# First attention layer: the biases as one row added by TensorE, and the normalised rows by VectorE

### What is the reference?

```python
q = hidden_state @ Wq + bq
k = encoder_hidden_state @ Wk + bk
v = encoder_hidden_state @ Wv + bv          # 8 groups of 8 columns, each read by 4 of 32 heads
...
attn = jax.nn.softmax(scores, axis=-1)
out = jnp.einsum('bkgls,bksd->bkgld', attn, v)
out = out.transpose(0, 3, 1, 2, 4).reshape(b, l, H)
out = out @ Wo + bo
x = out + hidden_state
mu = jnp.mean(x, axis=-1, keepdims=True)
var = jnp.var(x, axis=-1, keepdims=True)
return (x - mu) * jax.lax.rsqrt(var + EPS) * gamma + beta
```

### Which lines change?

- The value bias and the output bias become one row, (value bias @ Wo + output bias), made once in PSUM by TensorE, split by VectorE into a rounded high and a rounded low part, and added in each projection by two matmuls with an identity matrix as the stationary side.
- GpSimd's sum of x and the output bias (bias0) goes; VectorE adds the projection straight to x.
- ScalarE's normalisation (normed0) goes; VectorE writes (y - mean) * root itself.
- TensorE turns the finished rows (with gamma and beta) from xr rather than the normalised rows, after GpSimd has written them, and ScalarE copies both column blocks in one instruction; the turned heads too are copied in one.
- The heads are divided in one VectorE instruction, with Wo's rows and the value bias in another order on the host.
- The lists of steps of all engines are reordered, and some waits with them.

```diff
--- before.py
+++ after.py
@@ -216,7 +216,8 @@
...
         aoT0 = sb("aoT0", [P, KT, P], where=l0)
-        xb0 = [sb(f"xb0_{t}", [P, D], where=l0) for t in range(2)]
+        rows0_parts = [sb(f"row0_{n}", [P, D], F32R, where=l0) for n in ("high", "low")]
+        ident0 = sb("ident0", [P, P], F32R, where=l0)
         y0 = [sb(f"y0_{t}", [P, D], where=l0) for t in range(2)]
...
@@ -335,8 +336,8 @@
...
-        ppe = Steps(sem, "prep_pe", ["k0", "v0", "v1a", "v1b"])
-        pdv = Steps(sem, "prep_dve", ["ones", "b0", "k0", "k0_rest", "v0", "m1"])
+        ppe = Steps(sem, "prep_pe", ["k0", "v0", "row", "v1a", "v1b"])
+        pdv = Steps(sem, "prep_dve", ["ones", "b0", "k0", "k0_rest", "v0", "row_sum", "row_high", "row", "m1"])
         act_v1 = sem("prep_act_ctx_values")
...
@@ -350,10 +351,10 @@
...
         E0 = tallies("l0_pe", own_pe, q=1, scores=QT_B, turned_a=4, turned_b=4, values=4, heads=4, heads_turned=2, projected=2, normed_turned=2)
-        A0 = tallies("l0_act", own_act, q_high=1, heads_out=4, weights=4, high=4, heads_turned=2, normed_turned=2, normalised=2)
+        A0 = tallies("l0_act", own_act, q_high=1, heads_out=4, weights=4, high=4, heads_turned=2, normed_turned=2)
         D0t = tallies("l0_dve", own_dve, q_low=1, masked=4, maxima=4, inverse=2, heads=2, sums=2, stats=2,
                       mean=2, eps=2, normed=2)
-        G0s = tallies("l0_pool", own_pool, k_high=1, k_low=1, shifted=4, root=2, scaled=2, rows=2, bias=2)
+        G0s = tallies("l0_pool", own_pool, k_high=1, k_low=1, shifted=4, root=2, scaled=2, rows=2)
...
@@ -488,7 +489,7 @@
...
-        SLOT_FIRST = ("e1 0A1 C0 C1 U U 0o0 0R0 C2 U U 0N0 C3 c0 U U 0H1 U U K k 0P1 U U U U 0Y1 C4 U U C5 U U 0o1 0R1 C6 U U "
+        SLOT_FIRST = ("e1 0A1 0o0 C0 C1 U U C2 U U 0N0 C3 c0 U U 0H1 U U K k 0P1 U U U U 0Y1 C4 U U C5 U U 0o1 C6 U U "
                       "C7 c1 U U 0N1 U U U U Q q U U U U W w U U U U M m").split()
...
@@ -735,28 +736,48 @@
...
             def normed_turned0(i, c):
-                wait(A0["normalised"], i, c)
-                if c == 0 and i + 2 < B:
-                    wait(D0t["q_low"], i + 2)
-                elif (i, c) == (B - 2, 0):
-                    wait(A1["k"], 0)
+                wait(G0s["rows"], i, c)
+                if (i, c) == (B - 1, 0):
+                    wait(A0["normed_turned"], B - 2, 1)
+                elif (i, c) == (B - 3, 1):
+                    wait(A1["q"], 0)
+                elif c == 0 or i == B - 1:
+                    wait(D0t["sums"], i, 1)
+                else:
+                    wait(D0t["sums"], i + 1, 0)
                 for kt in range(KT):
-                    last = tr(ps[:, 7, kt * P:(kt + 1) * P], xn0[c][:, kt * P:(kt + 1) * P], ident)
+                    last = tr(ps[:, 7, kt * P:(kt + 1) * P], xr[:, QT_B * i + c, kt * P:(kt + 1) * P], ident)
                 last.then_inc(E0["normed_turned"].sem, 1)
...
             def heads_turned0(i, c):
                 wait(D0t["heads"], i, c)
-                wait(A0["normed_turned"], i, c - 1)
-                if i == c == 0:
-                    wait(D0t["q_low"], 1)
+                if c == 0:
+                    if i:
+                        wait(A0["normed_turned"], i - 1, 0)
+                    else:
+                        pe.wait_ge(pdv.sem, pdv.now(0, "row"))
+                elif i + 2 < B:
+                    wait(D0t["q_low"], i + 2)
+                elif i == B - 2:
+                    wait(A1["k"], 0)
+                else:
+                    wait(A0["normed_turned"], i, 0)
                 for kt in range(KT):
...
+            def bias_row0():
+                wait(D0t["q_low"], 1)
+                for kt in range(KT):
+                    last = mm(ps[:, 7, 0:D], pvec("L0_bv", kt).broadcast_to([P, P]), wt(w0, W0, "wo")[:, kt, :], start=kt == 0, stop=kt == KT - 1)
+                last.then_inc(ppe.sem, ppe.did("row"))
+
             def projected0(i, c):
                 wait(A0["heads_turned"], i, c)
+                for part in range(2):
+                    mm(ps[:, 7, 0:D], ident0[:, :], rows0_parts[part][:, :], start=part == 0, stop=False)
                 for kt in range(KT):
-                    last = mm(ps[:, 7, 0:D], aoT0[:, kt, :], wt(w0, W0, "wo")[:, kt, :], start=kt == 0, stop=kt == KT - 1)
+                    last = mm(ps[:, 7, 0:D], aoT0[:, kt, :], wt(w0, W0, "wo")[:, kt, :], start=False, stop=kt == KT - 1)
                 last.then_inc(E0["projected"].sem, 1)
...
@@ -784,13 +805,15 @@
...
-            for step, i, k in steps0("T1 N-2 S2 V1 H-1 P-1 B0 T2 B1 V2 S3 N-1 T3 B2 H0 V3 P0 T4 Q2 B3 V4"):
+            for step, i, k in steps0("T1 S2 V1 H-1 P-1 B0 T2 B1 N-2 V2 S3 T3 B2 H0 V3 P0 T4 N-1 B3 Q2 V4"):
                 if step == "Q":
...
                         pe.wait_ge(dma_xT, 16)
+                    elif i == 2:
+                        wait(D0t["sums"], 0, 0)
                     elif i:
-                        wait(D0t["sums"], i - 2, 0)
+                        wait(A0["normed_turned"], i - 3, 1)
                     queries0(i)
...
@@ -802,6 +825,8 @@
...
                     turn0(i, k)
+                    if i == 0 and k == 1:
+                        bias_row0()
                     if i == B - 1 and k == 0:
...
@@ -817,6 +842,7 @@
...
                         wait(A1["q"], 0)
+                        wait(A0["normed_turned"], B - 3, 1)
                         project1(0, "k", 7)
...
@@ -1326,27 +1352,16 @@
...
-            def normed0(i, c):
-                wait(D0t["normed"], i, c)
-                wait(E0["normed_turned"], i, c - 2)
-                wait(G0s["scaled"], i, c - 2)
-                copy(xn0[c][:, :], y0[c][:, :], mv0[c][:, 1:2], mv0[c][:, 3:4]).then_inc(A0["normalised"].sem, 1)
-
             def normed_columns0(i, c):
                 wait(E0["normed_turned"], i, c)
-                for kt in range(KT):
-                    last = copy(xT[:, kt, bass.ds(i * S + c * P, P)], ps[:, 7, kt * P:(kt + 1) * P],
-                                pvec("L0_beta", kt), pvec("L0_gamma", kt))
-                last.then_inc(A0["normed_turned"].sem, 1)
+                copy(xT[:, :, bass.ds(i * S + c * P, P)], ps[:, 7, 0:D].rearrange("p (k n) -> p k n", k=KT)).then_inc(A0["normed_turned"].sem, 1)
             def heads_columns0(i, c):
...
                 wait(E0["projected"], i, c - 1)
-                for kt in range(KT):
-                    last = copy(aoT0[:, kt, :], ps[:, 7, kt * P:(kt + 1) * P], bias=pvec("L0_bv", kt))
-                last.then_inc(A0["heads_turned"].sem, 1)
-
-            for step, i, k in steps0("Q1 O0 R-2 C1 N-2 H-1 E2 O1 C2 E3 R-1 O2 N-1 C3 H0 E4 O3 C4 E5"):
+                copy(aoT0[:, :, :], ps[:, 7, 0:D].rearrange("p (k n) -> p k n", k=KT)).then_inc(A0["heads_turned"].sem, 1)
+
+            for step, i, k in steps0("Q1 O0 C1 H-1 E2 O1 C2 N-2 E3 O2 C3 H0 E4 O3 C4 N-1 E5"):
                 if step == "Q":
...
@@ -1366,8 +1381,6 @@
...
                     normed_columns0(i, k)
-                elif step == "R":
-                    normed0(i, k)
                 elif step == "H":
...
@@ -1544,8 +1557,6 @@
...
                         values_ctx1(k)
-                    elif move[:2] == "0R":
-                        normed0(i, k)
                     elif move[:2] == "0N":
...
@@ -1676,13 +1687,13 @@
...
+            advance(pdv, 0, "ones", v.memset(ones[:, :], 1.0))
             dve.wait_ge(dma_k, 32)
...
@@ -1690,6 +1701,15 @@
...
                                 const("half", e).unsqueeze(2).unsqueeze(3).broadcast_to([P, B * H1 // 4, 2, 1]), 1.0, None, ALU.mult)
+            def bias_row0():
+                dve.wait_ge(ppe.sem, ppe.now(0, "row"))
+                dve.wait_ge(dma_rowv, 48)
+                row0 = y0[0]
+                advance(pdv, 0, "row_sum", v.tensor_tensor(row0[:, :], ps[:, 7, 0:D], prow("L0_bo"), ALU.add))
+                v.tensor_copy(ident0[:, :], ident)
+                advance(pdv, 0, "row_high", v.tensor_copy(rows0_parts[0][:, :], row0[:, :]))
+                v.tensor_tensor(rows0_parts[1][:, :], row0[:, :], rows0_parts[0][:, :].bitcast(F32), ALU.subtract).then_inc(pdv.sem, pdv.did("row"))
+
             dve.wait_ge(ppe.sem, ppe.now(0, "k0"))
...
@@ -1748,9 +1768,9 @@
...
             def sums0(i, c):
                 wait(E0["projected"], i, c)
-                wait(G0s["bias"], i, c)
-                wait(A0["normalised"], i, c - 2)
-                own(D0t["sums"], i, c, v.tensor_tensor(y0[c][:, :], ps[:, 7, 0:D], xb0[c][:, :], ALU.add))
+                if i == c == 0:
+                    dve.wait_ge(dma_x, 16)
+                own(D0t["sums"], i, c, v.tensor_tensor(y0[c][:, :], ps[:, 7, 0:D], xr[:, QT_B * i + c, :], ALU.add))
                 own(D0t["stats"], i, c, v.bn_stats(st0[:, :], y0[c][:, :]))
...
@@ -1758,7 +1778,8 @@
...
             def normed0(i, c):
                 wait(G0s["root"], i, c)
```

(52 more changed lines are left out.)

### What does the profiler show before the change?

One profiled execution on the slowest core, in us unless ns is written; L12 is line 12 of the kernel. 1 busy time (PEld: TensorE's weight loads), 2 busy tenths in 40 slices (PEclk: granted clock), 3 DMA queues, 4 the chain that ended last, 5 costly groups with the idle time before them and its releaser, 6 DMA issues. The chain is left out here.

```text
span 1085.2 us, 18788 instructions
## 1 busy us (share of the span) xinstructions
PE 1010.9 (93%) x6628; PEld 765.6 (71%) x6628; DVE 732.6 (68%) x1518; ACT 625.7 (58%) x1138; POOL 503.3 (46%) x456
## 2 busy tenths in 40 slices
PE   6888888899999889999999999999999989998998
PEld 3666665466665556787778867888788668887887
DVE  5878865567667553256479968776698787873553
ACT  2778865466665664556368744443577544456443
POOL 3789966523331041113034427765344277766331
PEclk9989999899999999999999999999999999999999
DMA  9010022633332101200023210000232200000000
GB/s 299 18 32 2 1 73 68 178 96 96 97 96 68 53 28 39 68 2 20 1 79 98 84 45 1 1 1 1 78 98 79 79 1 1 1 1 1 20 30 30
DMA packets 37155, 55.97 MB, mean 52 GB/s; under 512 B 12551, under 2 KB 29511, under 8 KB 34759
## 3 DMA queue, kind: packets, MB, share of 16 engines
q1 hardware_dynamic: 34998, 54.25, 16.3%
q10 hardware_dynamic: 2064, 0.52, 0.2%
HBM read 45.34 MB, written 9.18 MB: 50 GB/s over the span
## 5 line engine op out<-in xcount | busy, mean ns | idle before, releaser
L1814 DVE TENSOR_REDUCE nm<-ps 128x1 f32<-128x320 f32 x256 | 114.2, 485 | 55.9 <-PE ps L837 53.5
L1261 ACT ACTIVATE pT<-ps 128x512 f32<-128x512 f32 (+1 forms) x144 | 73.8, 557 | 124.9 <-PE ps L1208 90.3
L2336 POOL TENSOR_TENSOR wl<-bun_m,wh 128x512 fp32r<-128x512 f32 x64 | 80.5, 1261 | 100.4 <-ACT wh L1261 100.4
L1217 PE MATMUL ps<-v,pT 128*128 128x256 f32 x512 | 118.8, 385 | 8.5 <-DVE xr L2095 4.9
L1217 PEld LDWEIGHTS ps<-v,pT 128*128 128x128 f32 x512 | 94.7, 190 | 27.1 <-ACT pT L1261 12.5
L2395 POOL TENSOR_TENSOR pn<-p,sm 128x1024 f32<-128x1024 f32 x32 | 60.9, 1904 | 82.6 <-DVE sm L2084 82.6
L989 PE MATMUL ps<-wb,hid_high 128*128 128x512 f32 x256 | 96.9, 416 | 0.0
L1264 ACT ACTIVATE p<-p 128x1024 f32<-128x1024 f32 (+1 forms) x64 | 68.3, 1067 | 46.3 <-DVE p L2076 43.2
L1264 ACT ACTIVATE pT<-ps 128x512 f32<-128x512 f32 x160 | 85.3, 607 | 15.8 <-PE ps L851 15.6
L837 PE MATMUL ps<-ks,qs 97*128 97x320 bf16 x256 | 69.9, 307 | 9.6 <-DVE nm L1814 6.3
L1899 DVE TENSOR_TENSOR hid_low<-hidf,hid_high 128x512 fp32r<-128x512 f32 x64 | 46.9, 734 | 42.8 <-ACT hid_high L1261 42.7
(11 more groups left out here) (242 smaller groups left out, 2683.8 us busy)
## 6 DMA issues: line engine op xcount, KB each, us to landing
bun_m<-in_heads SPq DMA_DIRECT2D x32, 515.0 KB, 3.5
ks<-k_parts SPq DMA_DIRECT2D x48, 160.0 KB
qs<-q_parts SPq DMA_DIRECT2D x48, 128.0 KB
q_parts<-qp SPq DMA_DIRECT2D x8, 384.0 KB, 3.4
k_parts<-kp SPq DMA_DIRECT2D x8, 384.0 KB, 2.8
w<-in_w SPq DMA_DIRECT2D x2, 1024.0 KB, 4.9
xr<-in_x SPq DMA_DIRECT2D x1, 2048.0 KB, 16.0
out<-xr SPq DMA_DIRECT2D x16, 128.0 KB, 1.7
```

The costliest lines, as they stand in the source:

```text
L1217: last = mm(o, pT3[half][:, n, :], v3[:, bass.ds(i, 1), 4 * half + n, :], start=half == 0 and n == 0, stop=half == 1 and n == 3)
L1261: return nc.scalar.activation(o, x, ACT.Identity, bias=bias, scale=scale)
L1814: v.tensor_reduce(nm1[i % 2][:, t, h:h + 1], ps[:, u % 2, 0:KEYS1], X, ALU.max, negate=True).then_inc(D1t["maxima"].sem, 1)
L2336: g.tensor_tensor(wl3[m % 2][:, cols], bun[m % BUNS][:, cols], wh3[m % 2][:, cols].bitcast(F32), ALU.subtract).then_inc(GH["low"].sem, 1)
```

### How fast was the old version?

| | us |
|---|---|
| time, median of 3 runs (1087.8 to 1088.85) | 1088.02 |
| span of the profiled execution | 1085.2 |
| TensorE busy, whole span | 1010.9 |
| VectorE busy | 732.6 |
| ScalarE busy | 625.7 |
| GpSimd busy | 503.3 |
| first and last start of the first layer's projection (16 tiles) | 40.9 and 178.2 |

### What happened to the run time?

Slower: a run takes 2.2% more time than it did.

The changed kernel took 1110.85 us (median of 4 runs, 1110.0 to 1113.9), the kernel before 1087.91 us: ratio 1.0219, 95% interval 1.0197 to 1.0242, so 23 us slower. The profiled spans are 1109.1 and 1085.2 us, both at a granted clock near full (0.992 and 0.989).

The account below looks back on a forecast made before the run. It held that no engine alone limits the first layer, whose tile steps hand over across engines. 14 tiles at 0.4 us (-5.6), bias row +1.4 and later turning 0 gave 1088.0 - 4.2 = 1083.8 us, range 1078 to 1089.5.

Parts of the forecast that it names:

- The later turning: TensorE's turning, now behind GpSimd's two passes: matters only at the last tile, where layer 1's first slot has other work; 0.
- ScalarE and GpSimd come earlier to the weights' exponential and shift: First layer, each tile: claimed alongside about 0.3 us out of the chain; part of the 0.4 us gain per tile.
- joined copies: First layer: one wider copy per pair, estimated 0.45 us each, replaces copies of 0.457 and 0.375 us; saves about 0.76 us.
- The other side that I named: TensorE's in-order queue stalls 0.4 us per tile at the turning, plus the added matmuls: about 1094 us; slower given 0.18.
- the bound of 0.275 us each: TensorE, per tile: two added rounded matmuls cost at most 0.275 us each, less when pipelined.
- The gain of 0.4 us per tile: First layer: net gain taken as 0.4 us per tile over 14 tiles, -5.6 us.
- The shorter chain: ScalarE's heads copy between two matmuls: the shorter copy takes about 0.3 us out of each tile's chain.
- wait for the projection: VectorE waits 7.1 us in 12 tiles for the projection; counted as lying on the path the shorter copy relieves.
- VectorE's added pass: VectorE, per tile: a pass over 256 columns in place of one over a single column, perhaps 0.15 us more.
- dividing the heads in one instruction: VectorE, per tile: said to offset the added pass over 256 columns; no size of its own given.
- The bias row's four VectorE passes: Making the row with the biases costs four VectorE passes once, about +1.4 us.

### Why was the prediction wrong?

I forecast 1083.8 us, 4.2 faster; the kernel took 1110.85 us, 23 us slower.

**The main cause of the measured time is the order of GpSimd's steps.** GpSimd carries the shift (the maximum subtracted) that each exponential of the first layer needs. The change moved its writing of the finished rows from one batch late to the batch of their root, ahead of a shift, and the next tile's root between two shifts. GpSimd then waited 6.86 us per batch, in front of shifts that the exponentials need, where it had waited 1.02 us; a batch (256 rows) grew from 16.20 to 20.58 us. With GpSimd's list alone reordered, each shift first and all the rest as changed, the kernel took 1085.35 us (ratio to before 0.9986, 0.9975 to 0.9997). With the changed order of GpSimd alone put into the kernel before (and the last tiles' rows placed as it needs), that one took 1110.75 us (1.0222). With this one list mended the loss is gone, and this one list alone makes it. (These two have their own runs of the kernel before, 1086.78 us.) How the loss divides between the rows and the root was not measured.

**The step that failed.** The prediction priced the instructions that the change adds and removes, and the reordered lists only as "The later turning ... matters only at the last tile ...: 0". It never asked of each list: which step now stands in front of the shift, and when is what it waits for made? The diff answers: GpSimd's rows went from G-4 to G-2, the tile whose root (R-2) stands just before them, and the next root (R-1) went ahead of a shift (M3). Each of these asks VectorE for something that VectorE, in its own list, makes after waiting for others. With the normalising step of every second tile moved ahead of two maxima in VectorE's list, which is 2.3 us sooner, the kernel came down to 1096.65 us; with the other one moved too it took 1101.58 us, no better, as GpSimd's wait only passed from the rows to the variance (a batch took 18.60 us in both; why the second is 5 us longer was not isolated, and at the same mean granted clock of 0.992 the two took 1099.05 and 1099.32 us). The full cure was in the list of the engine that waited.

**"ScalarE and GpSimd come earlier to the weights' exponential and shift" was the wrong way round.** Their busy time fell as forecast (GpSimd's 1.44 us of bias sums per batch; ScalarE's 0.60 us per tile; joined copies of 0.39 us), but ScalarE waited 23.6 us for the shift between 50 and 150 us of the span, where the kernel before shows no such wait. Work taken off an engine gives nothing while its queue stands at a wait.

**The other side that I named** (TensorE's queue stalled by the turning and the added matmuls, 1094 us) had the right kind of fault, a list that waits in its middle, on the wrong engine. The two bias matmuls took 0.392 and 0.280 us, more than the bound of 0.275 us each, but with them left out the kernel took 1113.02 us (1110.82 to 1115.15), no faster than with them. With both normalising steps moved and the queries right behind the first turning it took 1101.55 us, against 1101.58 us without that last move.

**The gain of 0.4 us per tile was mis-sized too.** In the changed kernel with only GpSimd's list mended, a batch of two tiles takes 16.9 us at full clock, against 16.20 before: a loss of about 0.35 us per tile. The shorter chain did show there (VectorE's wait for the projection fell from 7.1 to 1.1 us between 50 and 150 us), but VectorE's added pass, put at 0.15 us per tile, ate more than that. It takes 1.06 us on average, 12 times in that stretch, in place of a single-column step of 0.20 us, so 0.86 us more, since it now meets GpSimd at work; dividing the heads in one instruction, set against it, saves 0.07 us (0.42 against 0.49 us). VectorE is then the busiest engine (18.32 of 20 us at 110 to 130 us, TensorE 17.87), and GpSimd waits 7.1 us for its maxima. That VectorE is what holds that kernel's batches at 16.9 us is argued from this, not tested, and no second order of GpSimd's list was tried.

**That the kernel with only GpSimd's list mended is 1.4 us faster than the one before does not show the forecast gain.** In the profiled executions layer 1's first maximum starts at 171.4 us in it and at 171.2 us before, so its first layer gained nothing; and that was with a fall of the clock in the kernel before (0.50 of full from 68 to 72 us, where the other had 1.00), whose batch there took 19.03 us. The last maximum starts at 367.0 against 370.0 us, with another difference of clock between (0.50 before against 1.00 from 200 to 205 us), in code that the change hardly touches. At a mean granted clock of 0.992 the timed executions of the two overlap, 1085.07 to 1085.5 us before and 1084.65 to 1086.58 us with the list mended. That the clock makes the 1.4 us is read from these rows; no run tests it.

**What held.** The bias row's four VectorE passes cost 0.41 + 0.23 + 0.28 + 0.42 = 1.34 us, near the 1.4 forecast, and the following queries come 0.5 us later (46.80 against 46.30 us). The wait for the projection shrank in the changed kernel from 7.1 us in 12 waits to 4.8 us in 10. Both are small beside 23 us.

### What carries over to other kernels?

When a change reorders engines' lists, price the order before the instructions: for every step that moved, write down what it waits for, which engine makes that and what that engine must do first, and which step stands behind it that others wait for. A step whose result nobody needs soon (rows written back) belongs behind the step that feeds the loop, or a whole batch late. If all engines become less busy in a window while the time grows, look for a ring in the waits, and try the list of the engine that waits before that of the one it waits for: here the first gave back the whole loss, and the second 14 of 23 us. And before a small gain is put down to a change, compare the granted clock of the same stretches.

### What did the runs show of the hardware?

VectorE's SBUF-to-SBUF scaling pass over 128x256 float32 took 0.40 us with GpSimd idle. In the kernel with both of VectorE's normalising steps moved forward it took 1.97 us when it started 0.08 us after a 1.90 us GpSimd operation, ending 0.15 us after that one, and up to 2.22 us in the same kernel, that time beside a GpSimd operation of 2.32 us. In the changed kernel it stayed at a median of 0.404 us, as GpSimd stood waiting for it. VectorE's maxima and masked sums, which ran beside GpSimd all along, kept their 1.21 to 1.22 us. By the Trainium skill, page "SBUF — State Buffer", section "Who interferes with whom", VectorE and GpSimd share one pair of SBUF ports, a `tensor_scalar` can enter a mode that uses it, and "the other fully blocks"; this case's traces agree, with 1.97 against 0.40 us. The same section says that PE and ACT wait for no one, and the trace does not speak against it: ScalarE's form of the pass took 0.60 us in the kernel before, beside a GpSimd that was busy 18.27 of 20 us. So a pass of 0.60 us moved from ScalarE to a VectorE where it takes 0.40 us alone can cost 1.06 us beside a busy GpSimd.
